# Router logits as blockwise fp32r products inside the first normalisation, the shared MLP's gated products inside the routing chain, and the output biases as one product of 96 rows

**Profiler page.** How to read it: one execution, slowest core, us unless ns; L and a number is a source line. 1 busy time by engine, 2 the same in 40 slices (tenths; PEclk the granted TensorE clock), 3 DMA queues, 4 the chain that set the end, 5 groups by cost and what they waited for, 6 DMA issues and landing times. The chain is left out here.

```text
span 2006.5 us, 24787 instructions
## 1 busy us (share of the span) xinstructions
PE 1722.0 (86%) x7795; PEld 1046.5 (52%) x7795; DVE 1564.7 (78%) x2843; ACT 831.1 (41%) x1400; POOL 761.2 (38%) x463
## 2 busy tenths in 40 slices
PE   4888879777679998699588888888879999999997
PEld 1232323223357887588233333333657788778786
DVE  6999999999645998761488888884877766766768
ACT  5647464443112776332067777776221111111112
POOL 4898989896061998510140000000003311321200
PEclk7999989999879999799699999999989999999999
DMA  4334242331044997764543333330000000000002
GB/s 137 101 110 127 84 140 83 98 84 49 8 162 159 382 410 309 253 220 188 154 123 89 93 91 94 94 90 5 1 32 32 32 1 32 32 30 3 1 1 84
DMA packets 110652, 211.60 MB, mean 105 GB/s; under 512 B 18889, under 2 KB 35657, under 8 KB 109627
## 3 DMA queue, kind: packets, MB, share of 16 engines
q1 hardware_dynamic: 105403, 193.23, 29.4%
q0 software_dynamic: 5120, 16.78, 2.6%
HBM read 144.87 MB, written 62.65 MB: 103 GB/s over the span
## 5 line engine op out<-in xcount | busy, mean ns | idle before, releaser
L2037 DVE TENSOR_REDUCE att_top<-att_first 128x1 f32<-128x512 f32 x512 | 332.4, 687 | 69.4 <-PE att_first L1917 61.9
L551 DVE TENSOR_TENSOR_SCAN ssm_h<-ssm_da,ssm_dbx 128x512 f32<-128x512 f32 x256 | 307.2, 1220 | 6.4 <-ACT ssm_da L421 6.1
L291 POOL TENSOR_TENSOR ssm_dbx<-ssm_u,ssm_bbc 128x2048 f32<-128x2048 f32 x63 | 285.1, 4525 | 47.7 <-DVE ssm_h L551 47.3
L634 PE MATMUL ssm_y<-ssm_hc,all_ident 128*128 128x512 f32 x396 | 226.3, 660 | 76.3 <-DVE ssm_hc L502 70.2
L1999 ACT ACTIVATE att_prob<-att_second 128x1024 f32<-128x1024 f32 x256 | 248.1, 1022 | 86.2 <-PE att_second L1937 80.9
L421 ACT ACTIVATE ssm_da<-ssm_dt,ssm_minus_a 128x512 f32<-128x512 f32 x256 | 176.7, 690 | 199.4 <-DVE ssm_h L551 199.1
L2291 POOL TENSOR_TENSOR pairs_raw<-pairs_raw,pairs_scales 128x512 f32<-128x512 f32 x42 | 42.2, 1039 | 503.5 <-DMA pairs_raw<-in_w 503.5
L2421 ACT ACTIVATE ffn_silu<-ffn_pg 128x256 f32<-128x256 f32 x112 | 43.0, 384 | 408.5 <-PE ffn_pg L129 408.5
L1917 PE MATMUL att_first<-att_ks,att_qs 48*128 48x512 f32 x512 | 133.4, 510 | 64.6 <-DVE att_top L2037 50.0
L127 PE MATMUL ffn_pg<-pairs_wh,last_XH 128*128 128x512 f32 x448 | 177.6, 396 | 1.7 <-PEq L2095 1.7
L128 PE MATMUL ffn_pg<-pairs_wl,last_XH 128*128 128x512 f32 x448 | 177.5, 396 | 0.0
(11 more groups left out here) (313 smaller groups left out, 3766.6 us busy)
## 6 DMA issues: line engine op xcount, KB each, us to landing
all_X<-in_w SPq DMA_DIRECT2D x33, 769.0 KB, 7.4
ssm_bbc<-brow_dram SPq DMA_DIRECT2D x64, 256.0 KB, 4.2
ssm_cbs<-crow_dram SPq DMA_DIRECT2D x58, 256.0 KB, 3.4
mlps_raw<-in_w SPq DMA_DIRECT2D x16, 769.0 KB, 7.3
att_qs<-qk_dram SPq DMA_DIRECT2D x192, 64.0 KB, 2.2
att_ks<-qk_dram SPq DMA_DIRECT2D x192, 64.0 KB, 2.2
sorted_x<-ssm_zero SPq DMA_DIRECT2D x47, 256.0 KB, 3.7
sorted_y<-exp_y SPq DMA_DIRECT2D x47, 256.0 KB, 7.6
```

Source lines behind the costliest of these rows:

```text
L291: nc.gpsimd.tensor_tensor(dbx[:, n % 2], u[:, n // STATE % 2], bbc[:, n % RING, :].unsqueeze(1).to_broadcast([P, KC, NB]), ALU.mult).then_ ...
L551: nc.vector.tensor_tensor_scan(h[:, n % 2, c, :], da[:, i % 2, :], dbx[:, n % 2, c, :], 0.0, ALU.mult, ALU.add).then_inc(h_ready, 1)
L634: pe.matmul(y[:, c, :], g.ident[:], hc[:, k % 2, :], start=(m == 0), stop=(m == STATE - 1)).then_inc(y_own, 1)
L2037: nc.vector.tensor_reduce(top[w % 2][:, qt, item:item + 1], p_first[first_place(m) % FIRSTS][:], AX.X, ALU.max).then_inc(max_done, 1)
```

**Old kernel.**

| | before |
|---|---|
| time, median of 3 runs | 2013.06 us (2011.37 to 2013.71) |
| profiled execution | 2008.32 us, its span 2006.5 us |
| TensorE / VectorE / ScalarE / GpSimd busy | 86% / 78% / 41% / 38% of the span |
| TensorE's mean granted clock | 0.951 |
| first normalisation, us of the span | about 491 to 522 |
| logits, routing and shared MLP | 522 to 641 |
| sorted experts | from 641.7 |

**Computes.**

```python
x = _layernorm(x + ssm(x))
logits = x @ router_w + router_b                      # 16 experts
scores = softmax(logits) + router_bias
# keep the best 2 of 4 groups of experts, then the best 2 experts: gate[T, 16]
y = sum over e: gate[:, e] * ((silu(x @ ew1[e] + eb1[e]) * (x @ ew2[e] + eb2[e])) @ ew3[e] + eb3[e])
z = silu(x @ sw1 + sb1) * (x @ sw2 + sb2) @ sw3 + sb3 # shared MLP, 2 x 128 hidden
x = _layernorm(x + y + z)
```

**Change tried.** The general `normalise` is replaced by `normalise_and_score`, which also makes the logits: per block of 512 tokens, the 32 columns of high and low router weights are the stationary operand of eight fp32r products, copied out and turned into token-major `g.pl` while the block's later tiles are normalised; the last block is made behind the last tile. The weights and biases are split there too. In `route_and_share`, TensorE runs `up(0)` to `up(2)` at the start and `up(3)` while rows are placed; `hidden` and `low_part` of the first two steps stand inside VectorE's chain; `down` trails. Gates and biases are split into high and low parts, stacked as 3 x 32 rows, so that one fp32r product per tile replaces the fp32 one.

```diff
@@ normalise_and_score, TensorE @@
+            def products(out, first, last, chunks):
+                cols = slice(first * P, last * P)
+                for c in chunks:
+                    pe.matmul(out, both[:, c, :], g.XH[:, c, cols], start=(c == 0), stop=False)
+                    mm = pe.matmul(out, both[:, c, :], g.XL[:, c, cols], start=False, stop=(c == KC - 1))
+                return mm
+            def half_score(b, h):
...
+                mm = products(plT[0:PAIR, :], b * PER_BLOCK, (b + 1) * PER_BLOCK, range(2 * h, 2 * h + 2))
...
+            def last_score():
+                pe.wait_ge(lo_ready, TILES - 1)
+                products(pr[0][0:PAIR, 0:NB - P], TILES - PER_BLOCK, TILES - 1, range(KC))
+                pe.wait_ge(lo_ready, TILES)
+                products(pr[0][0:PAIR, NB - P:NB], TILES - 1, TILES, range(KC)).then_inc(logits_T, 1)
...
+            for m in range(TILES):
+                if m + RING - 1 < TILES:
+                    turn_in(m + RING - 1)
+                turn(m)
+                if m >= PER_BLOCK and m % PER_BLOCK >= 2:
+                    half_score(m // PER_BLOCK - 1, m % PER_BLOCK - 2)
+                if m >= 2 * PER_BLOCK and m % PER_BLOCK == 1:
+                    turn_scores(m // PER_BLOCK - 2)
+            last_score()
+            turn_scores(BLOCKS - 2)
+            turn_scores(BLOCKS - 1)
@@ route_and_share, TensorE @@
+                    if q == 0:
+                        pe.wait_ge(gate_ready, (1, 2, BLOCKS, BLOCKS)[j])
                     if e == 0:
                         t = PER_BLOCK * q + j
-                        pe.matmul(py[j][:], gT[:, t * P:(t + 1) * P], b3[:], start=True, stop=False)
+                        pe.matmul(py[j][:], gT[:, t * P:(t + 1) * P], g.b3[:], start=True, stop=False)
...
-            for n in range(2 * KC):
-                c, x = n // 2, (g.XH, g.XL)[n % 2]
-                for b in range(BLOCKS):
-                    mm = pe.matmul(plT[b * QUARTER:(b + 1) * QUARTER, :], rpad[:, c, :],
-                                   x[:, c, b * NB:(b + 1) * NB].bitcast(F32), start=(n == 0), stop=(n == 2 * KC - 1))
-            mm.then_inc(logits_T, 1)
...
             up(0)
...
             up(1)
+            up(2)
...
+            for b in (0, 1, 3):
+                turn_gates(b)
+            up(3)
+            pe.wait_ge(placed, 1)
+            turn_gates(2)
+            down(0)
+            up(4)
+            down(1)
+            up(5)
+            down(2)
+            down(3)
+            up(6)
+            down(4)
+            up(7)
+            for q in (5, 6, 7):
+                down(q)
@@ route_and_share, ScalarE: the gates' high part, twice @@
+                for k in range(2):
+                    nc.scalar.activation(gT[k * PAIR:(k + 1) * PAIR, b * NB:(b + 1) * NB], py[b][0:PAIR, :],
+                                         ACT.Copy).then_inc(gate_hi, 1)
@@ route_and_share, VectorE @@
+            do(nc.vector.tensor_tensor(lg[:], pl[:, :, 0:EXPERTS], rb[:].unsqueeze(1).to_broadcast(full), ALU.add))
+            do(nc.vector.tensor_tensor(lg[:], lg[:], pl[:, :, EXPERTS:PAIR], ALU.add))
...
             pick(g2[:], gm2[:], GROUPS, geq[:], gkey[:])
+            hidden(0)
...
+            low_part(0)
             pick(e1[:], ms2[:], EXPERTS, eq[:], key[:])
+            hidden(1)
...
+            low_part(1)
             dve.wait_ge(ranked, 1)
...
+            for n, b in enumerate((0, 1, 3)):
+                gate_low(n, b)
+            hidden(2)
+            gate_low(3, 2)
+            for q in range(2, STEPS):
+                if q > 2:
+                    hidden(q)
+                add(q - 2)
+                low_part(q)
+            add(STEPS - 2)
             add(STEPS - 1)
```

More of the change, by code:

```diff
@@ L667, in _, with normalise_and_score @@
             gather(STEPS - 1, LAST)
-def normalise(nc, g, tag, by_feature, out=None, quantise=False, gather=False, ahead=None):
+PAIR = 2 * EXPERTS
+def normalise_and_score(nc, a, g):
     with ExitStack() as ctx:
-        sb, ps, sem = scoped(nc, ctx, tag, reused=by_feature)
+        sb, ps, sem = scoped(nc, ctx, "ln1", reused=True)
+        RING, LAG = 4, 2
         stats = sb("stats", [P, TILES, 6])
@@ L682, in normalise @@
         eps = sb("eps", [P, 1])
[L683 to L695, removed]
@@ L706, in normalise @@
-        stats_ready, rstd_ready = sem("stats_ready"), sem("rstd_ready")
-        LAG = 3 if quantise else 2
-        block = ctx.enter_context(nc.Block())
[L711 to L726, removed]
+        router = sb("router", [P, KC, EXPERTS])
@@ new lines, in normalise_and_score @@
+        both = sb("both", [P, KC, PAIR], F32R)
+        lgT = [sb(f"lgT{k}", [PAIR, NB]) for k in range(2)]
+        b3 = sb("b3", [P, DIM])
+        pr = [ps(f"pr{k}", [P, DIM]) for k in range(RING)]
+        pt = [ps(f"pt{k}", [P, KC, P]) for k in range(2)]
+        plT = ps("plT", [P, NB])
+        turned, x_ready, x_turned, hi_ready, lo_ready = (sem("turned"), sem("x_ready"), sem("x_turned"), sem("hi_ready"),
+                                                         sem("lo_ready"))
+        stats_ready, var_ready, std_ready, rstd_ready, eps_ready = (sem("stats_ready"), sem("var_ready"), sem("std_ready"),
+                                                                    sem("rstd_ready"), sem("eps_ready"))
@@ new lines, in normalise_and_score, with _ @@
+        router_in, router_hi, router_lo = sem("router_in"), sem("router_hi"), sem("router_lo")
+        b3_zero, b3_in, b3_hi, b3_lo, gate_set = sem("b3_zero"), sem("b3_in"), sem("b3_hi"), sem("b3_lo"), sem("gate_set")
+        logits_T, copied_T, logits = sem("logits_T"), sem("copied_T"), sem("logits")
+        block = ctx.enter_context(nc.Block())
+        @block.sync
+        def _(sp):
+            sp.dma_start(router[:], a["router_w"].rearrange("(c p) e -> p c e", p=P)).then_inc(router_in, 16)
+            sp.dma_start(g.router_b[:], a["router_b"].partition_broadcast(P)).then_inc(g.router_in, 16)
+            for s in range(2):
+                sp.dma_start(g.raw[s][:], a["w123"][EXPERTS + s]).then_inc(g.shared_in[s], 16)
+            sp.wait_ge(b3_zero, 1)
+            for k in range(3):
+                sp.dma_start(b3[k * PAIR:k * PAIR + MLPS, :], a["b3"]).then_inc(b3_in, 16)
@@ new lines, in _ @@
+        @block.gpsimd
+        def _(pool):
+            pool.memset(b3[:], 0.0).then_inc(b3_zero, 1)
+            pool.wait_ge(router_in, 16)
+            pool.tensor_scalar(both[:, :, 0:EXPERTS], router[:], 1.0, 0.0, ALU.mult, ALU.add).then_inc(router_hi, 1)
+            pool.wait_ge(router_hi, 1)
+            pool.tensor_tensor(both[:, :, EXPERTS:PAIR], router[:], both[:, :, 0:EXPERTS].bitcast(F32),
+                               ALU.subtract).then_inc(router_lo, 1)
+            pool.memset(g.gate[:, EXPERTS:MLPS, :], 1.0).then_inc(gate_set, 1)
+            pool.memset(g.gate[:, MLPS:PAIR, :], 0.0).then_inc(gate_set, 1)
+            for s in range(2):
+                pool.wait_ge(g.shared_in[s], 16)
+                pool.tensor_scalar(g.wh[s][:], g.raw[s][:, 0:WN], 1.0, 0.0, ALU.mult, ALU.add).then_inc(g.shared_hi, 1)
+                pool.wait_ge(g.shared_hi, s + 1)
+                pool.tensor_tensor(g.wl[s][:], g.raw[s][:, 0:WN], g.wh[s][:].bitcast(F32),
+                                   ALU.subtract).then_inc(g.shared_lo, 1)
+            pool.wait_ge(b3_in, 48)
+            pool.tensor_scalar(g.b3[:], b3[0:3 * PAIR, :], 1.0, 0.0, ALU.mult, ALU.add).then_inc(b3_hi, 1)
+            pool.wait_ge(b3_hi, 1)
+            low = slice(PAIR, 2 * PAIR)
+            pool.tensor_tensor(g.b3[low, :], b3[low, :], g.b3[low, :].bitcast(F32), ALU.subtract).then_inc(b3_lo, 1)
@@ L736, in turn_in, with turn @@
                 mm.then_inc(turned, 1)
[L738 to L754, removed]
+            def turn(m):
+                pe.wait_ge(x_ready, m + 1)
+                if m >= 2:
+                    pe.wait_ge(lo_ready, m - 1)
+                for c in range(KC):
+                    mm = pe.transpose(pt[m % 2][:, c, :], g.X[:, m, c * P:(c + 1) * P], g.ident[:])
+                mm.then_inc(x_turned, 1)
@@ new lines, in products @@
+            def products(out, first, last, chunks):
[5 more added lines that the diff above has]
+            def half_score(b, h):
+                if h == 0:
+                    pe.wait_ge(router_lo, 1)
+                    pe.wait_ge(lo_ready, PER_BLOCK * (b + 1))
+                if h == 0 and b:
+                    pe.wait_ge(copied_T, b)
+                mm = products(plT[0:PAIR, :], b * PER_BLOCK, (b + 1) * PER_BLOCK, range(2 * h, 2 * h + 2))
+                if h:
+                    mm.then_inc(logits_T, 1)
@@ new lines, in last_score, with turn_scores @@
+            def last_score():
[3 more added lines that the diff above has]
+                products(pr[0][0:PAIR, NB - P:NB], TILES - 1, TILES, range(KC)).then_inc(logits_T, 1)
+            def turn_scores(b):
+                pe.wait_ge(copied_T, b + 1)
```

(192 more changed lines are left out.)

73 lines of the change are left out of this document (8 added, 65 removed).

**Estimate beforehand.** VectorE's wait for logits and serial chain, then TensorE's work, were taken to bound the changed stretch. TensorE's work would end near 607 us, 34 us earlier; less 1 us, that gave 33 us less, 1980 us, between 1973 and 1991.

**After the run.** New time over old: 0.9816, so faster.

| | before | after |
|---|---|---|
| time, median of 4 runs | 2012.21 us (2009.18 to 2013.71) | 1973.77 us (1973.68 to 1974.94) |
| ratio, 95% interval | | 0.9816 (0.9801 to 0.9831) |
| profiled execution | 2008.32 us, span 2006.5 us | 1974.94 us, span 1973.2 us |
| TensorE / VectorE / ScalarE / GpSimd busy | 86 / 78 / 41 / 38% | 87 / 79 / 42 / 39% |
| TensorE's mean granted clock | 0.951 | 0.958 |

The kernel is faster by 1.8%. The two traces differ by 33.3 us in span, and a lead of 33.5 us is there when the experts start; it arises between the last remainder of the normalisation and that start (121.5 us before, 87.7 us after, 33.8 us less). The stretches in front and behind are each as long as before within half a microsecond. The medians differ by 38.4 us, as the profiled execution of the kernel before was 3.9 us under its median and that of the kernel after 1.2 us above it.

What follows compares the result with a forecast made beforehand.

Steps and rivals of the forecast that it cites:

- VectorE's routing chain start: Behind the normalisation's last remainder, logits need an estimated 5 us, so the chain starts at about 526 us, 11 us earlier.
- the end of that chain, `placed`: VectorE's 23 us chain, grown by two hidden products and two remainders, brings `placed` near 552 us.
- The two gated products and two remainders: Hidden products and remainders added inside VectorE's routing chain, claimed to lengthen it by about 0.7 us each.
- TensorE's work from there on: From 526 us: 288 up and down products 67 us, biases 4, turns and ranks 6, stalls 3; ends near 607 us.
- 3 us of stalls: TensorE's waits around the gates in the shared MLP block, claimed at 3 us.
- The turns of the gates and the rank products: TensorE work in the routing block, claimed at about 6 us.
- sixteen single-pass bias products: TensorE's bias products in the shared MLP's downs, claimed at 4 us together.
- 1 us off for the experts' weights and for transposes held up in the normalisation: Deduction from the 34 us earlier end; weights for the first experts still land about when their stage starts.
- way to a slower kernel: Score products stall VectorE 1.5 us in each of 16 tiles, in-chain products wait for TensorE: 2018 us; chance slower 0.02.
- The total, 1980 us: Whole kernel's forecast time: 33 us less than before, between 1973 and 1991 us; chance faster 0.95.

**Why the prediction was right.**

The main cause, outright: the block between the normalisation and the experts is bound by TensorE, and the change took 20.6 us of TensorE's time out of the block (8.5 us of fp32 router products, 0.63 us of each of sixteen bias products, and 2 us that were not taken apart) and 15.7 us of its idle time, which the shared MLP's products now fill, at the price of 2.9 us more in front. The experts started 33.5 us earlier, and the spans of the two traces differ by 33.3 us, where the prediction had 33 us. Making 48 more fp32r products in that block lengthened it by 11.0 us, 0.23 us each, which shows that TensorE time added there is paid in full.

- The prediction had VectorE's routing chain start at about 526 us, 11 us earlier: it started at 524.88 us, 11.9 us earlier.
- It had the end of that chain, `placed` (each token's row in the sorted buffer is known), near 552 us: it came at 553.43 us. The two gated products and two remainders that now stand in the chain cost 2.5 us where 2.8 us were summed; not foreseen was a wait of 2.87 us for a load that is issued when the block begins, and that the earlier chain now reaches before it has landed.
- It had TensorE's work from there on, 77 us and 3 us of stalls, set the end, at 607 us: TensorE was busy for 78.3 us, waited for 0.8, 0.5 and 2.2 us around the gates, and the last add ended at 607.47 us. That the work fits so well is in part luck. The turns of the gates and the rank products took 3.6 us, not 6 us, and the sum left out the lower clock, which cost 1.6 us in the first `up` and 1.6 us in the first `down`.
- It had sixteen single-pass bias products at 4 us: at full clock they take 3.7 us. A tile takes 0.93 us with them and 1.57 us with fp32, so 10.2 us are saved over sixteen tiles; but the gates now need a remainder that VectorE makes behind the whole chain, and 4.2 us went back in a later start and in the lower clock behind that wait.
- It took 1 us off for the experts' weights and for transposes held up in the normalisation: the experts' stage itself is unchanged, 193.7 us before and 194.0 us after up to the first product of the projection behind it. But the loads are now nearly the limit: with 7.5 us of TensorE's work left out the experts started only 1.7 us earlier, and the projection no earlier at all.
- Its way to a slower kernel was that the router's score products hold up the normalisation, and that the in-chain products wait for TensorE: TensorE took 8.6 us more in that stage, and the last remainder started at 520.55 us instead of 520.22 us; the in-chain products show no wait.

The parts are not worth the same. Put back one at a time, the order of the shared MLP's work cost 14.1 us, the fp32 logits 9.2 us and the fp32 bias product over 128 rows 5.7 us, together 29.0 us of the 33.8 us by which the stretch up to the experts became shorter; the rest of 4.8 us is shared among them and was not taken apart.

The total, 1980 us against 1973.77 us, was off by 6 us, and what was off is the base of the sum: 33 us, worked out from the trace of an execution of 2008.32 us, were taken from the median of 2013.06 us. Over 18 further executions the kernel before took from 2006.8 to 2013.7 us, and its two later sets have medians of 2009.65 and 2009.22 us. From the execution that was traced, the same sum gives 1975.3 us.

One fp32 bias product over 128 rows took 0.86 us and one fp32r product 0.23 us, a factor of 3.7. On such passes, the Trainium skill's page "FP8 and Floating Point Precision", section "TensorE Precision Notes", says that true fp32 takes four passes through the array; the two times agree with it.

In the trace before, after 5.0 us of idle time, the first step of the shared MLP's `down` began at a granted clock of 0.50, and the clock rose near 573 us (1.00 from 573 to 576.5 us). On the clock, the Trainium skill's page "TensorE: Matmul & The Clock Gate", section "What's actually happening", says that the throttled state is the default and that activity releases it; the trace before agrees. The kernel with the fp32 bias product over only 32 rows does not fit it in so plain a form, as TensorE was busy there by the records for 23 us while the clock was at 0.51.

**What to carry to other kernels.**

Read a block by one engine's account, work plus idle time, and ask of each part of a change which of the two it takes away: here a chain that ended early, with the shared MLP's products left behind it, still left the block 14.1 us longer than with the products inside it. When TensorE's part has shrunk, ask what comes next: here it is the scatter and the loads, 52 us from `placed`, so that less work on TensorE won 1.7 us of 7.5 us at the experts' start and nothing behind them. When a chain is moved forward, look for what it used to find ready, such as loads issued at the block's start, for these become its new waits (2.87 us here). And subtract a gain read from a trace from the time of the execution that the trace shows.

**What the runs showed of the hardware.**

An fp32 product over 32 rows was no cheaper than one over 128 rows with zeros: a tile of the first half's `down`, all at full clock, took 1.95 us with 32 rows (554.46 to 556.41 us) and 1.57 us with 128 (552.80 to 554.37 us); three fp32r products of 0.23 us are in each. With 32 rows the granted clock also fell to 0.51 for 23 us of uninterrupted work; with 128 rows it stayed at 1.00 in the one trace there is. That the rows are the reason was not shown beyond these two traces.
